# Earlier statistics and high passes at each batch's end, reordered folds, and identity products in the tail of a two-layer attention kernel

## The diff under test

Seven edits, in the order of the diff. ScalarE signals each half of x1's normalisation by itself, and in batch 0 its `high_fold` comes after the normalisations. In the batch without a further x (batch 6) the fourth key-value projection stands ahead of `project_out`, and ScalarE takes it ahead of the exponentials. VectorE runs `spread` ahead of `split_attn`, and makes xn_hi of x1 by halves. Batch 0's `low_values_weights` goes behind the split of x1, and TensorE waits for it only in `project_values`. `project_t` makes its eight passes on xn_hi first, the four on xn_lo last. In the start `key_value(0, 0)` stands behind the first fold columns and the group variance. In the tail 15 products of the identity with itself (`keep_busy`, existing helper) are added.

```diff
@@ ScalarE: normalise
-                last.then_inc(xn_ready[k], 1)
+                    if k == 1 or c == CC - 1:
+                        last.then_inc(xn_ready[k], 1)
@@ ScalarE: batch
                 take_kv(b + 1, 2)
+                if not has_x:
+                    take_kv(b + 1, 3)
                 if has_prev:
                     exponentials(b - 1, 0)
                     exponentials(b - 1, 1)
-                take_kv(b + 1, 3)
+                if has_x:
+                    take_kv(b + 1, 3)
...
-                if not has_prev:
-                    high_fold(wvo_hi, 3)
                 normalise(1, b)
                 if has_x:
                     normalise(0, b + 2)
+                if not has_prev:
+                    high_fold(wvo_hi, 3)
@@ VectorE
+            def split_x1(b):
+                for c in range(CC):
+                    dve.wait_ge(xn_ready[1], CC * b + c + 1)
+                    dve.tensor_copy(xn_hi[1][:, c, :], xn[1][:, c, :]).then_inc(xn_hi_done[1], 1)
+                dve.wait_ge(xn_hi_done[1], CC * (b + 1))
+                dve.tensor_tensor(xn_lo[1][:, :, :], xn[1][:, :, :], xn_hi[1][:, :, :].bitcast(FP32), ALU.subtract).then_inc(xn_split[1], 1)
@@ VectorE: batch
                 statistics(b + 2, ks, moments_of(1, b))
+                spread(b + 2, ks)
                 if has_prev:
                     split_attn(b - 1)
-                spread(b + 2, ks)
                 variance(b + 2, ks)
                 coefficients(b + 2, ks)
                 if has_prev:
                     final_sum(b - 1)
-                else:
+                split_x1(b)
+                if not has_prev:
                     low_values_weights()
-                split_xn(1, b)
@@ TensorE: project_t
+                passes = [(g, c, m) for c in range(CC) for m in range(CC) for g in (g_hi, g_lo)]
+                for n, (g, c, m) in enumerate(passes):
+                    if n % (2 * CC) == 0:
+                        pe.wait_ge(xn_hi_done[1], CC * b + c + 1)
+                    pe.matmul(t_bank[:, m * TOKENS:(m + 1) * TOKENS], g[:, c, m * P:(m + 1) * P], xn_hi[1][:, c, :],
+                              start=(n == 0), stop=False)
                 pe.wait_ge(xn_split[1], b + 1)
-                for m in range(CC):
-                    last = product(t_bank[:, m * TOKENS:(m + 1) * TOKENS],
-                                   [((g_hi[:, c, m * P:(m + 1) * P], g_lo[:, c, m * P:(m + 1) * P]),
-                                     (xn_hi[1][:, c, :], xn_lo[1][:, c, :])) for c in range(CC)])
+                for c in range(CC):
+                    for m in range(CC):
+                        last = pe.matmul(t_bank[:, m * TOKENS:(m + 1) * TOKENS], g_hi[:, c, m * P:(m + 1) * P], xn_lo[1][:, c, :],
+                                         start=False, stop=(c == CC - 1 and m == CC - 1))
@@ TensorE: project_values
+                if t == 0:
+                    pe.wait_ge(fold_split, 2)
+                    pe.wait_ge(r_split, 2)
@@ TensorE: batch
+                if not has_x:
+                    pe.wait_ge(o_flipped, 2 * TT * (b + 1))
+                    project_kv(b + 1, 3)
                 project_out(b, 1)
                 project_out(b, 0)
                 if has_x:
                     pe.wait_ge(kv_taken, TILES * (b + 1) + TT)
                     transpose_x(b + 2)
-                project_kv(b + 1, 3)
+                    project_kv(b + 1, 3)
...
                     fold_values(0)
                     fold_values(1)
-                    pe.wait_ge(fold_split, 2)
-                    pe.wait_ge(r_split, 2)
@@ TensorE: start
             group_mean(1, ONLY_X)
-            key_value(0, 0)
             pe.wait_ge(bias_step, 2)
             pe.wait_ge(wot_done, 1)
             fold_columns(0, 0, 1)
             group_variance(1, ONLY_X)
+            key_value(0, 0)
@@ TensorE: tail
+            keep_busy(2)
             pe.wait_ge(vp_lo_done, TT * LAST)
...
             last.then_inc(xt_ready[1], 1)
+            keep_busy(4)
             group_mean(LAST + 2, ONLY_X1)
+            keep_busy(3)
             group_variance(LAST + 2, ONLY_X1)
+            keep_busy(3)
             transpose_weights(LAST - 1, bank[4])
+            keep_busy(3)
```

More of the change, by code:

```diff
@@ L612, in coefficients, with split_x @@
                 dve.scalar_tensor_tensor(nbias[:, ks, :], gmean[:, ks, :], -1.0, rstd[:, ks, :], ALU.mult, ALU.mult).then_inc(coef_ready, 1)
[L614 to L618, removed]
+            def split_x(b):
+                dve.wait_ge(xn_ready[0], b + 1)
+                dve.tensor_copy(xn_hi[0][:, :, :], xn[0][:, :, :]).then_inc(xn_hi_done[0], 1)
+                dve.wait_ge(xn_hi_done[0], b)
+                dve.tensor_tensor(xn_lo[0][:, :, :], xn[0][:, :, :], xn_hi[0][:, :, :].bitcast(FP32), ALU.subtract).then_inc(xn_split[0], 1)
+            def split_x1(b):
[4 more added lines that the diff above has]
+                dve.tensor_tensor(xn_lo[1][:, :, :], xn[1][:, :, :], xn_hi[1][:, :, :].bitcast(FP32), ALU.subtract).then_inc(xn_split[1], 1)
             def mask_kv(b, axis):
@@ L702, in batch @@
                     mask_kv(b, 0)
-                    split_xn(0, b + 1)
+                    split_x(b + 1)
                     low_t(b - 1)
@@ L834, in _ @@
             make_mask(1)
-            split_xn(0, 1)
+            split_x(1)
             take_columns()
@@ L1037, in project_t @@
             def project_t(b):
+                passes = [(g, c, m) for c in range(CC) for m in range(CC) for g in (g_hi, g_lo)]
[4 more added lines that the diff above has]
+                              start=(n == 0), stop=False)
                 pe.wait_ge(xn_split[1], b + 1)
-                for m in range(CC):
-                    last = product(t_bank[:, m * TOKENS:(m + 1) * TOKENS],
-                                   [((g_hi[:, c, m * P:(m + 1) * P], g_lo[:, c, m * P:(m + 1) * P]),
-                                     (xn_hi[1][:, c, :], xn_lo[1][:, c, :])) for c in range(CC)])
+                for c in range(CC):
+                    for m in range(CC):
+                        last = pe.matmul(t_bank[:, m * TOKENS:(m + 1) * TOKENS], g_hi[:, c, m * P:(m + 1) * P], xn_lo[1][:, c, :],
+                                         start=False, stop=(c == CC - 1 and m == CC - 1))
                 last.then_inc(t_ready, 1)
             def project_values(b, t):
-                if t == 0 and not (isinstance(b, int) and b == LAST - 1):
-                    pe.wait_ge(xn_ready[0], b + 3)
+                if t == 0:
+                    pe.wait_ge(fold_split, 2)
+                    pe.wait_ge(r_split, 2)
+                    if not (isinstance(b, int) and b == LAST - 1):
+                        pe.wait_ge(xn_ready[0], b + 3)
                 product(vp_banks[t][:, 0:WIDE],
```

## What the kernel has to compute

```python
def layer0(x):                     # 16 heads of 16, no softmax, along columns and along rows
    q, k, v = split(x @ w_qkv)
    return ((q @ k.T) * d ** -0.5 @ v) @ w_out      # summed over both axes
def layer1(x):                     # one head, softmax, along rows and along columns
    q, k, v = x @ Wq.T + bq, x @ Wk.T + bk, x @ Wv.T + bv
    r = softmax(q @ k.T - gw * dist) @ v            # summed over both axes
    return r @ Wo.T + bo
x = x + layer0(group_norm(x))
x = x + layer1(group_norm(x))
```

## The kernel as it stood

| | |
|---|---|
| median of 3 runs | 243.06 us (241.1 to 245.51) |
| profiled execution | 239.87 us, span 237.8 us |
| TensorE busy | 211.5 us, 89% of the span |
| VectorE, ScalarE, GpSimd busy | 70%, 49%, 29% |
| granted TensorE clock, mean | 0.971 |
| TensorE waits before the variance product | 4.3 us, 8 times |
| v_wide from issue to landing, median | 2.0 us |

### One profiled run, no edit

How to read it: one execution, slowest core, us unless ns; L and a number is a source line. 1 busy time by engine, 2 the same in 40 slices (tenths; PEclk the granted TensorE clock), 3 DMA queues, 4 the chain that set the end, 5 groups by cost and what they waited for, 6 DMA issues and landing times.

```text
span 237.8 us, 7818 instructions
## 1 busy us (share of the span) xinstructions
PE 211.5 (89%) x3176; PEld 184.9 (78%) x3176; DVE 166.3 (70%) x449; ACT 117.3 (49%) x289; POOL 69.1 (29%) x96
## 2 busy tenths in 40 slices
PE   7897899968999899989998999799979999984884
PEld 6556879957898789878987989698968898872772
DVE  5795578569834995499657965698459934895463
ACT  2554415265444934393637372656457444724341
POOL 6400160036041443226124604450434241303000
PEclk9999679999999999999999999999999999999589
DMA  6983000330023201330133003400231022200002
GB/s 213 328 187 68 28 3 20 89 72 3 3 49 85 88 0 38 88 94 0 28 88 105 0 17 88 116 0 6 45 84 49 3 44 47 92 3 0 0 0 88
DMA packets 16129, 14.01 MB, mean 59 GB/s; under 512 B 3696, under 2 KB 15600, under 8 KB 16112
## 3 DMA queue, kind: packets, MB, share of 16 engines
q1 hardware_dynamic: 14848, 12.14, 19.6%
q10 hardware_dynamic: 1264, 1.64, 2.1%
HBM read 7.47 MB, written 2.10 MB: 40 GB/s over the span
## 4 chain that ended last, share of the span: by engine, by line
PE 64%; DVE 10%; ACT 6%; issue 5%; SPq 5%; DMA 4%; POOL 3%; ACTq 1%; POOLq 0%; DVEq 0%
PE bank L919 25%; PE tiled L919 16%; PE tiled L1020 6%; SPq L243 5%; DMA v_wide<-k_v 4%; PE tiled L1003 2%; POOL rstd L302 2%; PE bank L926 2%; DVE xn_lo L618 2%; DVE xn_hi L616 2%; PE bank L1168 2%; PE bank L1089 1%; ACT k_v L379 1%; ACTq L473 1%; PE bank L937 1%
## 5 line engine op out<-in xcount | busy, mean ns | idle before, releaser
L390 ACT ACTIVATE kv<-tiled,head_scale 128x256 f32<-128x256 f32 x64 | 24.7, 500 | 4.8 <-PE tiled L1003 4.7
L402 ACT ACTIVATE o_hi<-o_turned 128x256 fp32r<-128x256 f32 x30 | 12.9, 522 | 28.0 <-DVE o_turned L632 28.0
L302 POOL TENSOR_TENSOR rstd<-var_eps,minus_half 128x4 f32<-128x4 f32 (+1 forms) x10 | 9.0, 898 | 60.7 <-DVE var_eps L607 60.7
L293 POOL TENSOR_TENSOR xt_lo<-xn,xn_hi 128x256 fp32r<-128x256 f32 x14 | 18.4, 1332 | 24.8 <-DVE xn_hi L616 24.8
L1003 PE MATMUL tiled<-v_wide,k_v 64*32 64x128 f32 x1024 | 17.9, 273 | 6.5 <-DMA v_wide<-k_v 4.0
L624 DVE TENSOR_TENSOR kv<-tiled,block_mask 128x512 f32<-128x512 f32 x32 | 19.9, 678 | 2.4 <-PE tiled L1003 2.4
L1003 PEld LDWEIGHTS tiled<-v_wide,k_v 64*32 64x32 f32 x1024 | 14.4, 105 | 9.2 <-issue 8.2
L632 DVE STREAM_TRANSPOSE o_turned<-tiled 128x512 f32<-128x512 f32 x32 | 20.1, 684 | 1.4 <-PE tiled L1020 1.4
L379 ACT ACTIVATE k_v<-bank 128x512 f32<-128x512 f32 x24 | 14.4, 604 | 12.0 <-PE bank L919 9.3
L371 ACT ACTIVATE xn<-bank,nbias,rstd 128x256 f32<-128x256 f32 x28 | 13.6, 564 | 11.7 <-DVE nbias L612 11.7
L335 POOL TENSOR_TENSOR attn<-exp_col,inv_sum 128x512 f32<-128x512 f32 x6 | 6.2, 1041 | 44.4 <-DVE inv_sum L683 44.4
(11 more groups left out here) (268 smaller groups left out, 663.1 us busy)
## 6 DMA issues: line engine op xcount, KB each, us to landing
v_wide<-k_v SPq DMA_DIRECT2D x122, 32.0 KB, 2.0
x_res<-in_x_dram SPq DMA_DIRECT2D x8, 256.0 KB, 3.0
x_in<-in_x_dram SPq DMA_DIRECT2D x7, 256.0 KB, 2.8
out_dram<-y_out SPq DMA_DIRECT2D x7, 256.0 KB, 2.4
wqkv_in<-in_L_conv_w_qkv_dram SPq DMA_DIRECT2D x2, 384.0 KB, 6.2
wqkv_in<-in_L_conv_w_qkv_dram ACTq DMA_DIRECT2D x2, 384.0 KB, 7.7
wout_in<-in_L_conv_w_out_dram SPq DMA_DIRECT2D x8, 64.0 KB, 4.4
wl<-in_L_conv_Wk_dram ACTq DMA_DIRECT2D x1, 256.0 KB, 3.3
```

What stands on the lines that cost most here:

```text
L293: pool.tensor_tensor(xt_lo[:, c, :].rearrange("p (w h) -> p w h", w=SIDE), by_axis(xn[0][:, c, :], 0), by_axis(xn_hi[0][:, c, :].bitcast(F ...
L302: pool.tensor_tensor(rstd[:, ks, :], var_eps[:, ks, :], minus_half[:, ks, :], ALU.pow).then_inc(rstd_ready, 1)
L390: last = act.activation(kv[axis][:, 1, :, :, :, head // 2, own].rearrange("p t c s e -> p (t c s) e"), tiled[:, axis, 1, :].rearrange("p ( ...
L402: last = act.activation(by_axis(o_hi[:, axis, p, :], axis), flipped(axis, p), ACT.Copy)
```

## On the chip

New time over old: 0.9667, so faster.

The changed kernel takes 235.12 us (median of 10 runs, 232.16 to 239.16); the kernel before took 242.47 us in 10 runs beside it. The ratio is 0.9667 with a 95% interval of 0.9605 to 0.973: 8.1 us less. Medians here are of all runs, while each ratio leaves out the slowed ones (over 1.5% above the fastest of the same kernel), so it is not the quotient of the medians. The profiled execution took 234.43 us, with a span of 232.6 us, 5.2 us under the span before. The profiled execution of the kernel before, 239.87 us, was shorter than all ten timed ones (from 240.16), so this pair of traces shows only a part of the 8.1 us; no trace shows where the rest lies.

A forecast was written before the change was run, and what follows sets the result against it. TensorE was taken to bound the kernel in every batch, so its pauses count. Gains of 4.0 + 1.4 + 1.4 + 0 + 1.5 = 8.3 us lead from 243.1 to 234.8 us, between 231 and 239.

The forecast's parts named there:

- The loop ends: At four batch ends, TensorE's wait for the low part of the normalised x1 (3.7 us in all) yields 4.0 us.
- The step that failed: Before t, eight high passes of 0.12 us fit into a pause of 1.03 us: about 1.0 us at each of four ends.
- The placements: Before the second key-value product, their DMA wait takes over the early spread's gain, a pause of 0.48 us per variance product.
- Start: Folds ahead of batch 0's second key-value product fill its DMA wait of 1.8 us, worth 1.4 us.
- Batch 0's fold: In batch 0 the fold wait of 2.1 us goes, but placements then hold the product some 0.6 us: 1.4 us.
- Batch 6 and the last batch: In batch 6 the fourth projection no longer covers the sum x1, which costs what it gives: 0.
- Fifth end: At the fifth batch end the DMA wait for the placements stays the bound; no gain counted there.
- Tail: Identity products fill the tail's pauses; holding full clock saves up to 3 of six us at half clock; 1.5 us taken.

## Afterwards

### Why the prediction was right in its time and wrong in some of its steps

The forecast was 234.8 us, in a range of 231 to 239, and 235.12 us was measured. The main cause of the gain is the loop's batch ends: with the early spread and t's high passes first as the only edits, loop batches (from one batch's layer 0 queries to the next's) took 23.87 us instead of 24.94 and the kernel 5.1 us less (ratio 0.9789, 0.9701 to 0.9877). The second cause is the tail, where the identity products hold the granted clock at 1.00: it took 20.2 us from the last x1 to the end in each of five traces with them, and 22.2 to 22.8 us in the three without them, 22.45 in the otherwise same kernel.

- **The loop ends, as a sum: right.** The forecast was 1.0 us at each of four ends, for a wait of TensorE for the low part of the normalised x1. The three that can be read undisturbed gave 1.07 us each (24.94 to 23.87). The fourth, from batch 1 to 2, gave 2.20 us, but 1.10 us of that was a pause of the kernel before, put down to "issue", which the changed kernel did not have there.
- **Which edit brings it: wrong.** The step that failed gave the whole 1.03 us pause before t to the high passes, and said of the early spread "I expect little of it", because the placement DMAs (the eight that put the next values into v_wide) would take its gain over. With only t's old order put back into the changed kernel, loop batches took 24.06 us: the high passes are worth 0.20 us beside the early spread. With only spread put back behind the weights' low part they took 24.33 us on average: the early spread is worth 0.46 us beside the high passes, and 0.88 us without them (24.94 to 24.06, with the high part made by halves). The high passes without the early spread gave 0.61 (24.94 to 24.33). The two are not additive, 0.88 and 0.61 make 1.07 together: both act on the one chain weights' copy, spread, variance, power, normalisation, high part, low part, t. Spread put ahead moves that whole chain forward, and so the low part whose lateness I had booked as the other edit's gain.
- **What the high passes can't jump.** With the high passes first but spread late, t starts right behind the key-value product, but VectorE makes the low part and then the masks (its multiplications of kv by the block mask) in program order, 2.5 us of them, and the queries waited 0.3 us for the masks at each loop end. Fitting eight passes into the gap before t was a sum over one wait, without asking what the next wait would be.
- **The placements: the mechanism was right, its weight was not.** They did become the limit: TensorE waits 0.66 us for them at each loop end of the changed kernel. But with four of eight placements left out, loop batches fell only from 23.87 to 23.6 us, where TensorE waits 0.3 us for the masks instead. So three limits of a loop end lie close together: the low part comes back 0.20 us behind the changed kernel's end, the masks stand 0.25 us ahead of it. What the early spread wins does not vanish in the DMA wait, since before, with t waiting until 129.45 us for the low part, the placements were there at about 127.2.
- **The DMA chain by its rows.** Eight issues, 0.64 us apart, follow one copy by ScalarE, and the last lands 2.0 us after its issue began: 115.42 to 122.67 in the changed kernel (start of the copy to start of the product that waited) and 120.03 to about 127.2 before (the last issue near 125.2, and 2.0 us), 7.2 us both times. The Trainium skill, "DMA: Bandwidth & Descriptors", section "Anatomy of one DMA", fits a fixed cost of about 2 us to a DMA whatever its size, for those that GpSimd issues. The 2.0 us of these 32 KB transfers, issued by SyncE, are close to that.
- **Start: half of the size in this pair of traces.** The forecast was 1.4 us for the folds ahead of batch 0's second key-value product. Its queries did start 1.5 us earlier (31.96 to 30.46), but they moved further into the half-clock stretch of the start (26.1 to 33.0 us) and took 3.2 us instead of 2.5, so that 0.8 us was left. The size is not safe: among the traces of kernels with this same start, these queries began between 30.5 and 34.4 us.
- **Batch 0's fold: half of the size.** The forecast for the wait of 2.1 us that goes was 1.4 us, with a DMA wait of 0.6 in its place. The DMA wait was 1.3 us, and from the end of batch 0's queries to the first t product 0.6 us was gained, in one pair of traces.
- **Batch 6 and the last batch: forecast as 0, a loss in the traces, its price open.** The fourth projection of batch 6, now ahead of `project_out`, was to cost what it gives. The new wait for x1 is there with 0.8 us. The stretch from batch 6's queries to the last x1 took 3.1 us longer in the profiled pair: that wait, a pause of 1.7 us put down to "issue", and products at a granted clock of 0.72 between 199 and 205 us. With the projection put back the kernel took 232.05 us (ratio 0.9614, 0.9492 to 0.9736), not to be told from 0.9667; in its one trace, of an execution of 236.97 us, TensorE waited 1.99 us for the placements instead. But a part of the loss is not this edit's: with the two loop edits alone the same stretch took 34.3 us, 2.1 more than before. There the wait for batch 7's placements grew from 0.52 to 1.83 us and the granted clock fell behind it. The prediction had no term for that.
- **Fifth end (batch 5 to 6), forecast to stay bound by the DMA wait: right, short on the loss.** The DMA wait stayed (1.43 us before, 1.72 after), and in the changed kernel's trace the clock fell to 0.50 for 3.4 us behind it. The stretch took 26.43 us, against 24.72 with batch 6's projection put back, where the wait was 1.55 us and the clock held; so the fall cost about 1.5 us.
- **Tail: right, too small.** The forecast was 1.5 us for the identity products and 2.0 to 2.6 came, since the clock held all the way. The products delayed nothing: from the last x1 to ScalarE's normalisation it took 5.24 us with them and without them.

That the whole came out within 0.4 us of the forecast is in good part luck. In the traces the terms that were too large (start, fold) and one that was too small (tail) met, and 4.2 us were lost between batch 5's queries and the last x1, which the prediction put at nothing. The pair of traces gained 5.2 us, the medians 7.4 and the ratio 8.1.

### What to carry to other kernels

Before crediting a pause to an edit, follow the chain behind its last wait back to where two edits touch it: edits on one chain share one gain, and the sum of their prices counts it twice or gives it to the wrong one. Ask for each removed wait which wait stands next on the same engine and how far behind; here they were the masks, 0.3 us of wait, and the placements, 0.66 us. Idle TensorE in a latency-bound tail was not free here, since the granted clock fell to 0.50 and the products of t behind it took 0.21 us each instead of 0.12: small products that fit into the pauses paid 2.0 to 2.6 us.

### What the runs showed of the hardware

The clock in the tail, TensorE in windows of 2 us of the kernel before (busy, granted clock):

```profile
216.00:218.00 2.00, 0.65 (x5) 1.00 0.00 0
218.00:220.00 2.00, 0.60 (x4) 1.00 0.00 0
220.00:222.00 2.00, 1.02 (x7) 0.68 0.00 0
222.00:224.00 2.00, 2.00 (x11) 0.50 0.00 0
```

and of the changed kernel:

```profile
212.00:214.00 2.00, 1.83 (x15) 1.00 0.00 0
214.00:216.00 2.00, 1.71 (x13) 1.00 0.00 0
216.00:218.00 2.00, 1.98 (x15) 1.00 0.00 0
218.00:220.00 2.00, 1.70 (x14) 1.00 0.00 0
```

The fall to 1.2 GHz comes behind the thinly used stretch and hits the full one. No pause before it was longer than 1.2 us, but several came close together (busy 0.65 and 0.60 us in two windows of 2 us). In the batches a single pause was followed by a fall in some traces (1.72 us at 171 us of the changed kernel) and not in others (2.12 us at 179 us with the two loop edits alone), so its length alone does not decide.

VectorE's cast of a 512-column tile took 0.41 us, but 0.93 us where GpSimd's sum x1b ran beside it. The Trainium skill, "Advanced Engine Details and Errata", section "VectorE Performance Modes", says that VectorE's two-port instructions and GpSimd's block each other, as they share a port. The trace's pair of times agrees.

In every trace one or more pauses of TensorE of 0.4 to 1.9 us are put down to "issue" and stand at different places: 1.1 us in batch 1's queries before, 1.7 us in batch 7's key-value product after. What they are stays open; they are large enough to hide or fake a term of this sum in a single pair of traces.
